# Scores of a sequence in two halves of eight chunks, blocks of the experts between them, and new orders on all engines, in a fused recurrent and expert layer

## What was changed

The scores of a sequence are issued in two calls of eight chunks (64 matmuls) each. Between them stand the down block 5 and the up block 9 of the sequence before and the up block 0 of the present one. In the kernel before the 128 matmuls stand in one piece. All orders are new with it: the gate projection goes one round later, the product by rows too, the transposes of y and of the experts' weights, the down blocks 8 and 9 and the projections of the branches move, the PSUM banks R are shared out anew, and TensorE's hardware loop starts at round 4 in place of 3. On GpSimd the statistics of a sequence are computed one round later; on ScalarE the copy of the transposed x for the v projection stands at the end of a round. All engines run one round less at the end. The readers of the renumbered banks on ScalarE and VectorE (left out in the diff below) take the new banks.

```diff
--- before.py
+++ after.py
@@ -267,25 +267,25 @@
 
                 def body(i):
                     store_r(i)
-                    spread_r(i - 2)
-                    store(i - 4)
-                    if i + 7 != 0:
-                        load(i + 7)
-                    spread(i - 2, 7)
-                    store_comb(i - 1)
                     spread(i - 1, 0)
                     spread(i - 1, 1)
                     spread(i - 1, 2)
                     spread(i - 1, 3)
                     spread(i - 1, 4)
                     spread(i - 1, 5)
+                    store(i - 3)
+                    if i + 7 != 0:
+                        load(i + 7)
                     spread(i - 1, 6)
+                    spread(i - 1, 7)
+                    store_comb(i)
+                    spread_r(i)
 
                 load(0)
                 sp.dma_start(w_raw[:, FF * P:SHARED * P], w_up[:, FF * P:SHARED * P]).then_inc(s_wff, 16)
                 sp.dma_start(w_raw[:, SHARED * P:], w_up[:, SHARED * P:]).then_inc(s_wlate, 16)
                 sp.dma_start(w_dn[:, :], w_down).then_inc(s_wdn, 16)
-                for i in range(-7, NB + 4):
+                for i in range(-7, NB + 3):
                     body(i)
                 for i in range(2):
                     sp.wait_ge(s_out[i], 16 * NB // 2)
@@ -318,7 +318,7 @@
                     if is_first(s):
                         pe.wait_ge(s_ident, 16)
                     wait(pe, s_norm, s + 1)
-                    bank_free((s - 1, s_sil, N_BLK * (s - 1) + 1))
+                    bank_free((s - 1, s_ctr, s))
                     transposes(R, xn).then_inc(s_xt, 1)
 
                 def project_v_gate(s):
@@ -374,13 +374,14 @@
                                                         k_rows[tokens, cols], v_rows[tokens, cols], start=True, stop=True)
                     last.then_inc(s_u, 1)
 
-                def scores(s):
+
+                def scores(s, half):
                     if not live(s):
                         return
                     wait(pe, s_um, s + 1)
                     wait(pe, s_kh, 4 * (s + 1))
                     wait(pe, s_qt, s + 1)
-                    for n in range(CHUNKS):
+                    for n in range(CHUNKS // 2 * half, CHUNKS // 2 * (half + 1)):
                         cols = slice(CHUNK * n, CHUNK * n + CHUNK)
                         for h in range(GROUPS):
                             group = slice(32 * h, 32 * h + 32)
@@ -420,8 +421,8 @@
                     if not live(s):
                         return
                     wait(pe, s_yn, s + 1)
-                    bank_free((s, s_mul, N_MOE * s + 7))
-                    transposes(R + 1, yn).then_inc(s_yx, 1)
+                    bank_free((s + 1, s_sil, N_BLK * (s + 1) + 1), (s, s_mul, N_MOE * s + 7))
+                    transposes(R + 2, yn).then_inc(s_yx, 1)
 
                 def project_gate(s):
                     if not live(s):
@@ -429,8 +430,8 @@
                     if is_first(s):
                         pe.wait_ge(s_wlo, 2)
                     wait(pe, s_xlo, s + 1)
-                    bank_free((s - 1, s_tot, s), (s, s_mul, N_MOE * s + 1))
-                    split_matmul(R + 1, GATED, s).then_inc(s_gp, 1)
+                    bank_free((s, s_yt, s + 1))
+                    split_matmul(R + 2, GATED, s).then_inc(s_gp, 1)
 
                 def feed_forward_up(s, k):
                     if not live(s):
@@ -439,11 +440,11 @@
                         pe.wait_ge(s_wlo, 2)
                     if k == 0:
                         wait(pe, s_xlo, s + 1)
-                        bank = R
+                        bank = R + 1
                         bank_free((s, s_mul, N_MOE * s + 5))
                     else:
-                        bank = R + 2
-                        bank_free((s, s_mul, N_MOE * s + 6))
+                        bank = R
+                        bank_free((s - 1, s_tot, s), (s, s_mul, N_MOE * s + 4))
                     split_matmul(bank, FF + k, s).then_inc(s_fu, 1)
 
                 def project_branches(s):
@@ -451,14 +452,15 @@
                         return
                     if is_first(s):
                         pe.wait_ge(s_wdn, 16)
-                    bank_free((s + 1, s_mul, N_MOE * (s + 1) + 1), (s + 1, s_sil, N_BLK * (s + 1) + 2), (s, s_yt, s + 1))
+                    bank_free((s + 1, s_mul, N_MOE * (s + 1) + 4), (s + 1, s_mul, N_MOE * (s + 1) + 2),
+                              (s + 2, s_xlo, s + 3), (s + 1, s_ctr, s + 2), (s, s_fr, 2 * s + 2))
                     wait(pe, s_gelu, s + 1)
                     for k in range(2):
                         at = (D_FF + k) * P
-                        nc.tensor.matmul(banks[:, R + 1, :], w_dn[:, at:at + P], ff[:, k * T:(k + 1) * T],
+                        nc.tensor.matmul(banks[:, R, :], w_dn[:, at:at + P], ff[:, k * T:(k + 1) * T],
                                          start=k == 0, stop=False)
                     wait(pe, s_yg, s + 1)
-                    nc.tensor.matmul(banks[:, R + 1, :], w_dn[:, D_PROJ * P:], y_gated,
+                    nc.tensor.matmul(banks[:, R, :], w_dn[:, D_PROJ * P:], y_gated,
                                      start=False, stop=True).then_inc(s_f, 1)
 
                 def block_up(s, k):
@@ -468,26 +470,25 @@
                         pe.wait_ge(s_wlo, 3)
                     if k == 0:
                         wait(pe, s_xlo, s + 1)
-                    bank = (R, R + 1, R + 1, R + 2, R, R + 2, R, R + 2, R + 1, R)[k]
+                    bank = (R + 2, R + 1, R + 1, R, R + 1, R, R + 1, R + 2, R + 2, R + 1)[k]
                     if k == 0:
-                        bank_free((s - 1, s_mul, N_MOE * (s - 1) + 8), (s - 1, s_fr, 2 * (s - 1) + 1),
-                                  (s - 1, s_mul, N_MOE * (s - 1) + 5), (s - 1, s_mul, N_MOE * (s - 1) + 3), (s, s_xlo, s + 1))
+                        bank_free((s - 1, s_mul, N_MOE * (s - 1) + 7))
                     elif k == 1:
-                        bank_free((s - 1, s_yt, s))
+                        bank_free((s - 1, s_mul, N_MOE * (s - 1) + 8))
                     elif k == 2:
                         bank_free((s, s_sil, N_BLK * s + 2))
                     elif k == 3:
-                        bank_free((s - 2, s_res, s - 1), (s, s_ctr, s + 1))
+                        bank_free((s + 1, s_xlo, s + 2), (s, s_ctr, s + 1))
                     elif k == 4:
-                        bank_free((s + 1, s_xlo, s + 2), (s, s_sil, N_BLK * s + 1))
+                        bank_free((s, s_mul, N_MOE * s + 1))
                     elif k == 5:
                         bank_free((s, s_mul, N_MOE * s + 2))
                     elif k == 6:
                         bank_free((s, s_mul, N_MOE * s + 3))
                     elif k == 7:
-                        bank_free((s, s_mul, N_MOE * s + 4))
+                        bank_free((s - 2, s_res, s - 1), (s - 1, s_gs, s), (s - 1, s_yt, s), (s, s_sil, N_BLK * s + 1))
                     elif k == 8:
-                        bank_free((s, s_gs, s + 1))
+                        bank_free((s, s_mul, N_MOE * s + 6))
                     elif k == 9:
                         bank_free((s, s_fr, 2 * s + 1))
                     split_matmul(bank, SHARED + k, s).then_inc(s_up, 1)
@@ -511,60 +512,62 @@
                     if not live(s):
                         return
                     wait(pe, s_route, ROUTE_STEPS * (s + 1))
-                    bank_free((s - 1, s_fr, 2 * (s - 1) + 2))
-                    transposes(R + 2, comb, EXPERTS).then_inc(s_ct, 1)
+                    bank_free((s - 1, s_fr, 2 * (s - 1) + 2), (s - 2, s_tot, s - 1), (s - 1, s_mul, N_MOE * (s - 1) + 4),
+                              (s - 1, s_mul, N_MOE * (s - 1) + 2), (s, s_xlo, s + 1))
+                    transposes(R, comb, EXPERTS).then_inc(s_ct, 1)
 
                 def product_by_rows(s):
                     if not live(s):
                         return
                     wait(pe, s_prod, s + 1)
-                    bank_free((s + 2, s_ctr, s + 3), (s + 1, s_fr, 2 * (s + 1) + 2), (s + 1, s_mul, N_MOE * (s + 1) + 6),
-                              (s + 1, s_mul, N_MOE * (s + 1) + 4), (s + 1, s_mul, N_MOE * (s + 1) + 2), (s - 1, s_res, s))
+                    bank_free((s + 1, s_gs, s + 2), (s + 1, s_yt, s + 2), (s + 2, s_sil, N_BLK * (s + 2) + 1),
+                              (s + 1, s_mul, N_MOE * (s + 1) + 7), (s + 1, s_mul, N_MOE * (s + 1) + 6), (s - 1, s_res, s))
                     transposes(R + 2, product).then_inc(s_br, 1)
 
                 def body(i):
                     transpose_x(i)
+                    block_down(i - 2, 8)
                     outputs_of_chunks(i - 1)
                     block_up(i - 1, 2)
                     outputs_of_states(i - 1)
+                    project_gate(i - 2)
                     block_up(i - 1, 3)
+                    project_v_gate(i)
+                    project_k(i)
```

(125 more changed lines are left out.)

## The computation

```python
xn = layernorm(x)
# retention, on xn scaled by its rms
q, k, v, ff = split(rms_norm(xn) @ w_qkvff.T)          # 128, 128, 128, 256 wide
q, k = xpos(q), xpos(k, downscale=True)                # 16 heads of 8
scores = (q @ k.T) * 8 ** -0.5 * decay_mask            # per head, [512, 512]
y = group_norm(scores @ v) * gn_w + gn_b
y = (silu(xn @ w_gated.T + b_gated) * y) @ w_proj.T + b_proj
s = xn + gelu(ff) @ w_ff.T + y
# experts: best 2 of 4 groups, then best 4 of 16 experts by sigmoid(xn @ gate.T)
up = einsum('th,ehi->eti', xn, expert_up)              # 64 wide each
moe = einsum('te,eth->th', combine, silu(up) @ expert_down)
g = silu(moe + silu(xn @ shared_up) @ shared_down)
out = x + s * g
```

## Where the time went without the edit

| | us |
|---|---|
| median of 3 runs | 612.89 |
| lowest and highest | 607.34, 613.37 |
| the profiled execution, its time | 607.36 |
| its span | 605.5 |
| TensorE matmuls busy | 566.7 (94%) |
| VectorE busy | 404.5 (67%) |
| ScalarE busy | 424.8 (70%) |
| GpSimd busy | 304.5 (50%) |
| granted TensorE clock, mean | 0.963 |

### Profiler output for the unedited kernel

One profiled execution on the slowest core, in us unless ns is written; L12 is line 12 of the kernel. 1 busy time (PEld: TensorE's weight loads), 2 busy tenths in 40 slices (PEclk: granted clock), 3 DMA queues, 4 the chain that ended last, 5 costly groups with the idle time before them and its releaser, 6 DMA issues.

```text
span 605.5 us, 23754 instructions
## 1 busy us (share of the span) xinstructions
PE 566.7 (94%) x9664; PEld 397.8 (66%) x9664; DVE 404.5 (67%) x1224; ACT 424.8 (70%) x790; POOL 304.5 (50%) x476
## 2 busy tenths in 40 slices
PE   0489789999999999999999999999999999999996
PEld 0376476767677676767768676766767676676763
DVE  2766457768686857858676777847577684757742
ACT  2447577769697767869776786868678685867753
POOL 7873435628364653827465482826448382604212
PEclk9999799899999979899998999899899989989999
DMA  8406134260624426071432617061351607232141
GB/s 284 90 11 150 25 102 78 62 137 4 163 30 129 64 74 120 3 169 24 138 38 84 93 32 142 4 161 15 98 79 37 135 7 155 19 97 79 35 146 35
DMA packets 49938, 50.60 MB, mean 84 GB/s; under 512 B 13920, under 2 KB 30608, under 8 KB 49888
## 3 DMA queue, kind: packets, MB, share of 16 engines
q1 hardware_dynamic: 49072, 48.42, 35.3%
q10 hardware_dynamic: 576, 1.25, 0.6%
q0 software_dynamic: 240, 0.37, 0.2%
HBM read 45.27 MB, written 4.75 MB: 83 GB/s over the span
## 4 chain that ended last, share of the span: by engine, by line
PE 93%; DMA 2%; POOL 2%; issue 2%; DVE 1%; SPq 0%; POOLq 0%; ACT 0%; DVEq 0%
PE banks L305 30%; PE banks L507 24%; PE banks L387 11%; PE banks L311 7%; PE banks L458 5%; PE banks L414 4%; PE banks L401 4%; PE banks L373 3%; PE banks L333 2%; PE banks L461 2%; DMA x_in<-x 2%; POOL w_lo L1154 1%; PE banks L367 0%; POOLq L223 0%; POOL k_t L1102 0%
## 5 line engine op out<-in xcount | busy, mean ns | idle before, releaser
L507 PE MATMUL banks<-hidden,w_dn 128*128 128x512 f32 x320 | 171.6, 621 | 0.0
L305 PE MATMUL banks<-x_hi,w_hi 128*128 (+1 forms) x240 | 153.8, 641 | 3.6 <-DVE x_lo L774 3.0
L877 DVE TENSOR_TENSOR hidden<-banks,spread_w 128x512 f32<-128x512 f32 x128 | 88.1, 688 | 51.9 <-ACT banks L684 26.4
L684 ACT ACTIVATE banks<-banks 128x512 f32<-128x512 f32 x128 | 72.7, 576 | 65.2 <-PE banks L305 65.0
L305 PE MATMUL banks<-x_lo,w_hi 128*128 (+1 forms) x240 | 99.3, 414 | 0.0
L305 PE MATMUL banks<-x_hi,w_lo 128*128 (+1 forms) x240 | 98.1, 409 | 0.0
L1094 POOL TENSOR_TENSOR k_sin<-k_sin,rope 128x512 f32<-128x512 f32 x16 | 20.3, 1270 | 151.8 <-DVE k_sin L788 151.8
L630 ACT COPY v_heads<-v_rows 32x128 f32<-32x128 f32 x256 | 75.4, 295 | 3.4
L305 PEld LDWEIGHTS banks<-x_hi,w_hi 128*128 128x128 f32 x240 | 48.1, 201 | 38.9 <-issue 33.1
L387 PEld LDWEIGHTS banks<-q_t,k_heads 32*128 32x128 f32 x2048 | 64.4, 202 | 13.2 <-issue 11.4
L507 PEld LDWEIGHTS banks<-hidden,w_dn 128*128 128x128 f32 x320 | 59.5, 197 | 13.0 <-issue 1.4
(11 more groups left out here) (124 smaller groups left out, 1050.0 us busy)
## 6 DMA issues: line engine op xcount, KB each, us to landing
spread_w<-comb_dram SPq DMA_DIRECT2D x256, 128.0 KB, 3.2
x_in<-x SPq DMA_DIRECT2D x16, 256.0 KB, 9.6
r_all<-r_dram SPq DMA_DIRECT2D x16, 256.0 KB, 8.4
out<-result SPq DMA_DIRECT2D x16, 256.0 KB, 8.8
rope<-t_rope ACTq DMA_DIRECT2D x2, 512.0 KB, 10.6
w_dn<-w_down SPq DMA_DIRECT2D x1, 832.0 KB, 11.7
w_raw<-w_up SPq DMA_DIRECT2D x1, 640.0 KB, 8.0
comb_dram<-comb_t SPq DMA_DIRECT2D x16, 32.0 KB, 1.6
```

The lines of the kernel that those rows point to most:

```text
L305: last = nc.tensor.matmul(banks[:, bank, :], w[a][:, block * P:(block + 1) * P], xs[c], start=i == 0, stop=i == 2)
L507: nc.tensor.matmul(banks[:, O, :], w_dn[:, at:at + P], hidden[k % N_HIDDEN], start=k == 0, stop=k == N_BLK - 1).then_inc(s_dn, 1)
L684: nc.scalar.activation(bank, bank, ACT.Silu).then_inc(s_sil, 1)
L877: nc.vector.tensor_tensor(hidden[k % N_HIDDEN], banks[:, (R, R + 1, R + 1, R + 2, R, R + 2, R, R + 2, R + 1, R)[k], :], spread_w[m], ALU.m ...
```

## Forecast, written ahead of the run

The prediction took TensorE as the bound, with lost clock as the gain: 16 to 18.7 us back plus small start, wait and end terms, summed as 607.4 - 17 = 590 us, 8 times in 10 between 583 and 603.

## Timing with the edit

The kernel now needs 14.3% more time.

The changed kernel takes 697.66 us (median of 10, 692.14 to 700.44), the kernel before 611.22 us in the same comparison: a ratio of 1.1429, with a 95% interval of 1.1383 to 1.1474. The profiled execution took 697.48 us, its span is 695.6 us.

The account below looks back on a forecast made before the run.

Parts of the forecast that it names:

- other engines' waits cost nothing there: From 100 to 568 us TensorE's matmuls are busy 466.12 of 468 us, so waits of other engines were taken as free.
- the start and the end: Earlier first k on GpSimd may give 1 to 2 us at the start; a later gate may cost about 1 us.
- one more wait that the profile gives as "issue": One more written-out round may add a wait for instructions like the existing one of 1.12 us.
- The strongest way to the other side: TensorE waits each round for a bank or the experts' weights: 1.5 us in 16 rounds, 24 us, ending at 614 us.
- The clock mechanism: Clock drops after about 3 us of small score matmuls; halves last about 1.9 us, keeping it full: 16 to 18.7 us back.
- the first sequence's scores, 7.05 us: Scores were said to take 7.05 us at half clock and 3.77 at full clock.
- margins of 1 us or more ahead of TensorE's waits: From the order of the calls, what TensorE waits for was expected ready 1 us or more ahead.

## Afterwards

### Why the prediction was wrong

The prediction said 590 us, faster by 3 to 4%, because two halves of the scores would keep TensorE's clock at full speed. The kernel took 697.66 us, 14% more than before.

**The main cause is the place of one DMA, which the prediction did not look at.** Once per sequence 512 scale factors are written to DRAM in elements of 4 bytes. The new order of the DMA-issuing engine puts this store right ahead of the spreads of the experts' weights, and so right ahead of the outputs on TensorE, two trains of 128 and 120 records of small matmuls. In nearly each round one of these trains or both then break off, for 4 us on average and up to 8 us in a round, and the other engines soon stand idle with TensorE. With the store alone moved behind the spreads, the changed kernel took 605.8 us in place of 697.66, and the idle time before the outputs fell from 69.6 to 5.7 us. With the store alone moved ahead of the spreads, the kernel before took 701.7 us, with 69.7 us of such idle time. With the store left in the bad place but written in four rows of 512 bytes, the changed kernel took 610.3 us.

**Idle time and clock together make the sum.** Against the kernel with the store moved, the span of the changed kernel is 92.2 us longer (695.6 less 603.4). Of these 63.1 us are time without a matmul (102.3 less 39.2) and 29.1 us longer matmuls (593.3 less 564.2). The second comes with the first: from 336 to 339 us TensorE does nothing, and from 339 to 345 us the clock is 0.50; with the store moved, the mean clock is 0.988. So the change meant for the clock ended with a lower mean clock, 0.908 against 0.963, though not by the scores: from the second sequence on, its halves and what stands between them took 6.35 to 6.37 us each time, as with the store moved.

**The step that failed: "other engines' waits cost nothing there", and a sum made of matmuls and waits alone.** The prediction took TensorE's 466 busy of 468 us as safe, listed the clock, the start and the end, and allowed 1.12 us for one more wait that the profile gives as "issue". What a moved transfer does to TensorE stood in no term; it cost 92 us. The diff did show it: `store_comb` and the spreads change places around a `store_r` that is a context line. The strongest way to the other side was sought in a bank or in the routing chain on VectorE, 1.5 us in each round and 614 us at the end; the real one was some 6 us in each round and came from a queue.

**The page warned, in part.** In the kernel before the same store also slows the DMA: from 339 to 342 us, behind its burst at about 336 us, the DMA engines are at a share of 0.97 and move 28 GB/s.

```profile
333.00:336.00 3.00, 3.00 (x18) 2.45 (x17) 2.63 (x5) 2.95 (x6) 0.00 (x0) 1.00 0.65 203
...
339.00:342.00 3.00, 3.00 (x12) 1.86 (x10) 2.50 (x10) 2.12 (x6) 0.50 (x2) 1.00 0.97 28
```

TensorE is busy for all of those 3 us, in 12 records, large matmuls of 512 columns. The disturbance was there before; it fell on a stretch that it did not harm. That it harms trains of small matmuls could not be read from this, since none ran then.

**The clock mechanism was right.** The prediction said that the scores in one piece lose the clock and that halves keep it. Without the misplaced store, the kernel with the scores in halves took 605.8 us and with the scores in one piece 621.75 us; the granted clock was 0.988 and 0.935. The prediction gave the halves 16 to 18.7 us; in the new order they bring 16 us. One of its readings does not bear on this sum: it took the first sequence's scores, 7.05 us, as those at half clock, but the profile gives the clock there as 1.00, so half clock is only inferred from their length.

**Yet even without the store the kernel ends 16 us above the 590 us.** The same 14 rounds, from the second sequence's scores to the last one's, in the kernel before and then in the one with the store moved:

```profile
74.22:564.70 490.48, 487.08 (x8454) 342.26 (x8453) 347.17 (x1052) 367.72 (x687) 252.32 (x386) 0.96 0.36 79
68.06:557.27 489.21, 481.39 (x8453) 330.50 (x8453) 364.00 (x1060) 366.63 (x686) 257.68 (x389) 1.00 0.34 80
```

The clock is back at 1.00, and yet the stretch is only 1.3 us shorter. In the kernel before 9 of these rounds are longer than the 33.5 us of a round at full clock (its scores start at 284.5 and at 318.04 us), by 21 us in all. But a round of the new order takes 34.6 to 34.7 us (one goes from a store of the experts' weights at 323.69 us to the next at 358.37 us), some 15 us more in 14 rounds, and its first three rounds take 5 us more still. The start and the end were mis-sized as well: the second sequence's scores begin 6.2 us earlier (1 to 2 us were forecast), and from the last scores to the end it takes 5.3 us more (about 1 us was forecast); these two nearly cancel. The "margins of 1 us or more ahead of TensorE's waits" were not there. In each round TensorE comes from the branches' last projection to the feed-forward up projection and finds its bank not yet read by VectorE. First the kernel with the store moved, then the kernel before at the same projection:

```profile
308.44 1.02 PE L463 MATMUL banks<-y_gated,w_dn 128*128 128x512 f32 x2
309.68 0.50 PE L305 MATMUL banks<-x_hi,w_hi 128*128 x1 [0.21 <-DVE hidden L880]
```

```profile
303.07 1.02 PE L461 MATMUL banks<-y_gated,w_dn 128*128 128x512 f32 x2
303.53 0.80 PE L305 MATMUL banks<-x_hi,w_hi 128*128 x1
```

From start to start it is 1.24 us against 0.46 us. Over the first 14 rounds the excess adds up to 11 us of those 20; the rest stays open. VectorE is late there. In the kernel with the store moved its timeline, and that of GpSimd, show why:

```profile
306.47 2.56 DVE L812 TENSOR_SCALAR k_heads<-k_t,head_of 128x512 f32<-128x512 f32 x2
308.94 0.68 DVE L880 TENSOR_TENSOR hidden<-banks,spread_w 128x512 f32<-128x512 f32 x1
```

```profile
306.06 1.27 POOL L1111 TENSOR_TENSOR q_sin<-q_sin,rope 128x512 f32<-128x512 f32 x1 [1.64 <-DVE q_sin L804]
307.41 1.33 POOL L1118 TENSOR_TENSOR q_t<-q_cos,q_sin 128x512 f32<-128x512 f32 x1
```

The two expansions of k (k times the mask of some heads, 512 columns each) take 2.56 us. Over the whole kernel the mean of one is 898 ns in the new order, against 484 ns before. All 32 that start while GpSimd is in one of these two operations take 1.13 to 1.49 us and end 0.28 to 0.29 us after it; the other 32 take 0.46 to 0.48 us. In the kernel before, from the second round on, one expansion starts 0.2 us ahead of GpSimd's first operation and takes 0.47 us, while GpSimd's takes 1.42 us in place of 1.27; another starts in the last 0.1 us of the second operation and keeps its 0.48 us. So in these traces an expansion that starts well inside GpSimd's operation waits for its end. No run took the two apart.

**What stays open is how the writes reach TensorE.** From 336 to 339 us, while TensorE stands still, no packet of instructions is on its way, a train breaks at no fixed record, and 256 writes cause 0.83 of the idle time that 512 do. The Trainium skill, "DMA: Bandwidth & Descriptors", section "Specifications", says that below 512 B a DMA engine does a read-modify-write; the trace agrees in so far as the same 2 KB in pieces of 512 bytes leave no such gap (610.3 us); a read-modify-write itself is in no trace. The same page of the Trainium skill, section "Why small descriptors are slow (HBM only)", holds that transfers within SBUF are spared the penalty; here the same small pieces to SBUF left the time at 608.82 us. Why matmuls, which read no DRAM, wait for such writes is shown by no run here. All times of this study come from executions under the profiler, so its own records of instructions, dense in such trains, may have a part in it too; this was not tried.

### What to carry to other kernels

When the order of a DMA queue changes, list for each transfer what ran beside it before and what runs beside it after, lines that the diff leaves as context included. A store in elements of 4 bytes to DRAM is to be kept away from trains of small matmuls, or written in rows; here its place was worth 92 us and its contents 2 KB. A long piece of small matmuls split in two with full matmuls between kept the clock at 1.00 and gained 16 us over the same order with one piece, but only the time of each round, not a full clock, shows whether the new order has brought waits of its own.

### What the runs showed of the hardware

- 512 writes of 4 bytes to DRAM slow the traffic behind them for several us: 31 GB/s at a DMA share of 0.55 right after them, 236 GB/s at 0.76 some 6 us later.
- A train of small matmuls beside this stopped for 4.39 us in the round shown, without a semaphore. Large matmuls beside the same burst in the kernel before went on without a gap.
- The same pieces to SBUF, or the same bytes to DRAM in pieces of 512, did nothing of the kind (608.82 and 610.3 us).
- An expansion on VectorE (128 x 512, fp32, in SBUF) that starts well inside a GpSimd operation of 128 x 512 ends 0.28 to 0.29 us after that operation, 32 times of 32, and takes 1.13 to 1.49 us in place of 0.47.
- After such a gap the granted clock was 0.50 from 339 to 342 us and from 342 to 345 us.
